# Where the low half of the softmax exponentials is subtracted: GpSimd or VectorE

## The diff under test

The subtraction `plo = p_sb - phi` goes from GpSimd's program to VectorE's, right behind the cast that writes `phi`, with a drain between the two. The wait for the transposes of item i-2, which read the same buffer of `plo`, moves along. GpSimd no longer waits for `phi` and does nothing in the items; the signal `b_plo`, for which TensorE's transposes and ScalarE's later exponentials wait, now comes from VectorE.

```diff
@@ VectorE's program
             e.wait_ge(b_p, i + 1)
             e.tensor_copy(phi[p].ap()[:, 0:n_k], p_sb[p].ap()[:, 0:n_k]
                           ).then_inc(b_phi, 1)
+            if i >= 2:
+                e.wait_ge(b_t2, i - 1)
+            e.drain()
+            e.tensor_tensor(plo[p].ap()[:, 0:n_k], p_sb[p].ap()[:, 0:n_k],
+                            phi[p].ap()[:, 0:n_k], op=OP.subtract
+                            ).then_inc(b_plo, 1)
             e.wait_ge(b_t1, i + 1)
             e.tensor_copy(phiT[p].ap()[:, 0:n_k], psT[0].ap()[:, 0:n_k]
                           ).then_inc(b_e1, 1)
@@ GpSimd's program
         for i, (g, j, s, n_k, first, diag) in enumerate(items):
-            p = (i - first_item[g]) % 2
-            e.wait_ge(b_phi, i + 1)
-            if i >= 2:
-                e.wait_ge(b_t2, i - 1)
-            e.tensor_tensor(plo[p].ap()[:, 0:n_k], p_sb[p].ap()[:, 0:n_k],
-                            phi[p].ap()[:, 0:n_k], op=OP.subtract
-                            ).then_inc(b_plo, 1)
             if i + 1 < first_item[g + 1]:
                 continue
```

## The computation

```python
q = x @ Wq.T + bq; k = x @ Wk.T + bk; v = x @ Wv.T + bv     # x: layernorm of the input
scores = q @ k.T / sqrt(1024)
weights = softmax(where(causal, abs(scores), -inf))         # scores * sign(scores)
x = x_in + (weights @ v) @ Wo.T + bo
# then a second layernorm and a gated feed-forward block:
xr, xk = mix(x, x_prev, mu_r), mix(x, x_prev, mu_k)
x = x + sigmoid(xr @ Wr.T) * (relu(xk @ Wk2.T) ** 2 @ Wv2.T)
```

## Where the time went without the edit

| | us |
|---|---|
| median of 3 timed runs | 5311.87 |
| lowest and highest of them | 5171.24, 5817.15 |
| the profiled execution | 5166.42 |
| its span (slowest core) | 5164.9 |
| TensorE matmuls busy | 4171.0 (81%) |
| VectorE busy | 1572.7 (30%) |
| GpSimd busy | 925.4 (18%) |
| ScalarE busy | 479.4 (9%) |
| chain of waits: TensorE, VectorE, GpSimd | 66%, 12%, 6% |

### Its profile

One profiled execution on the slowest core, in us unless ns is written; L12 is line 12 of the kernel. 1 busy time (PEld: TensorE's weight loads), 2 busy tenths in 40 slices (PEclk: granted clock), 3 DMA queues, 4 the chain that ended last, 5 costly groups with the idle time before them and its releaser, 6 DMA issues.

```text
span 5164.9 us, 65625 instructions; the slowest of 8 cores (5140.7 to 5164.9 us)
## 1 busy us (share of the span) xinstructions
PE 4171.0 (81%) x24576; PEld 2392.0 (46%) x24576; DVE 1572.7 (30%) x3625; ACT 479.4 (9%) x1064; POOL 925.4 (18%) x852
## 2 busy tenths in 40 slices
PE   2999999996658886899867999986737888888888
PEld 1444444442324432444323444432326777777777
DVE  2323333321321222122322222223233434434342
ACT  2000000000000110011110111110011111111111
POOL 4222222221121001100012100000243121121211
PEclk7999999998789997999989999997969999999999
DMA  5111111113323122311306011120231101011010
GB/s 156 61 50 58 62 62 59 45 44 111 85 56 75 33 66 59 72 33 34 79 19 127 16 54 33 37 72 23 27 112 58 50 26 50 34 42 50 26 42 18
DMA packets 187477, 286.00 MB, mean 55 GB/s; under 512 B 19360, under 2 KB 126112, under 8 KB 186656
## 3 DMA queue, kind: packets, MB, share of 16 engines
q1 hardware_dynamic: 102688, 197.89, 13.1%
q10 hardware_dynamic: 50688, 67.13, 3.6%
q0 software_dynamic: 33792, 16.78, 3.0%
HBM read 197.84 MB, written 100.66 MB: 58 GB/s over the span
## 4 chain that ended last, share of the span: by engine, by line
PE 66%; DVE 12%; issue 6%; POOL 6%; DVEq 4%; ACT 3%; DMA 2%; SPq 1%; ACTq 0%; POOLq 0%
PE ps_d L569 3%; PE ps_c L681 3%; PE ps_d L685 3%; PE ps_d L681 3%; PE ps_d L683 3%; PE ps_c L685 3%; PE ps_c L683 3%; PE ps_c L569 3%; PE ps_d L571 3%; PE ps_d L573 3%; POOL plo L1179 2%; PE ps_c L573 2%; PE ps_c L571 2%; PE ps_a L445 2%; PE ps_a L447 2%
## 5 line engine op out<-in xcount | busy, mean ns | idle before, releaser
L1179 POOL TENSOR_TENSOR plo<-p_sb,phi 128x512 bf16<-128x512 f32 (+3 forms) x144 | 154.5, 1073 | 1640.6 <-DVE phi L845 1640.6
L569 PE MATMUL ps_d<-vhiT,phiT 128*128 128x512 bf16 x544 | 224.5, 413 | 55.8 <-DVE ploT L851 55.8
L569 PE MATMUL ps_c<-vhiT,phiT 128*128 128x512 bf16 x512 | 205.1, 400 | 55.6 <-DVE ploT L851 55.6
L1156 POOL TENSOR_TENSOR qk_l<-qk_f,qk_h 128x512 bf16<-128x512 f32 x128 | 147.8, 1154 | 560.5 <-DVE qk_h L776 560.5
L527 PE MATMUL ps_a<-khiT,qhiT 128*128 128x512 bf16 (+2 forms) x576 | 203.1, 357 | 50.6 <-DMA vloT<-svl 47.6
L1215 POOL TENSOR_TENSOR xr_lo<-xrf,xr_hi 128x256 bf16<-128x256 f32 x128 | 86.2, 673 | 825.9 <-DVE xk_hi L954 825.9
L571 PE MATMUL ps_d<-vloT,phiT 128*128 128x512 bf16 x544 | 223.1, 410 | 0.0
L573 PE MATMUL ps_d<-vhiT,ploT 128*128 128x512 bf16 x544 | 221.3, 407 | 0.0
L445 PE MATMUL ps_a<-yT_hi,wq_hi 128*128 128x512 bf16 x256 | 104.9, 410 | 134.3 <-POOL yT_lo L1140 60.3
L528 PE MATMUL ps_b<-kloT,qhiT 128*128 128x512 bf16 (+1 forms) x576 | 212.2, 368 | 0.0
L527 PE MATMUL ps_b<-khiT,qhiT 128*128 128x512 bf16 (+1 forms) x576 | 212.2, 368 | 0.0
(11 more groups left out here) (213 smaller groups left out, 9721.2 us busy)
## 6 DMA issues: line engine op xcount, KB each, us to landing
khiT<-skh SPq DMA_DIRECT2D x160, 128.0 KB, 4.3
kloT<-skl SPq DMA_DIRECT2D x160, 128.0 KB, 4.3
vhiT<-svh SPq DMA_DIRECT2D x80, 256.0 KB, 5.8
vloT<-svl SPq DMA_DIRECT2D x80, 256.0 KB, 6.1
xa<-x SPq DMA_DIRECT2D x32, 512.0 KB, 7.7
sx<-x SPq DMA_DIRECT2D x32, 512.0 KB, 14.0
sx<-at_bk POOLq DMA_DIRECT2D x64, 256.0 KB, 4.7
xin<-sx SPq DMA_DIRECT2D x32, 512.0 KB, 4.3
```

Source lines behind the costliest of these rows:

```text
L569: e.matmul(o, ph, half(vhiT[n % 2], kb, h), start=(kb == 0), stop=False)
L1156: e.tensor_tensor(qk_l[p].ap(), qk_f[p].ap(), qk_h[p].ap(), op=OP.subtract).then_inc(a_qkl, 1)
L1179: e.tensor_tensor(plo[p].ap()[:, 0:n_k], p_sb[p].ap()[:, 0:n_k], phi[p].ap()[:, 0:n_k], op=OP.subtract).then_inc(b_plo, 1)
```

## A guess before measuring

The prediction took TensorE, the last engine, running items in order, as the bound. Its 62.9 us wait for the subtraction, times 0.43 / 0.48, gave 56 us off the profiled 5166.4 us: 5110 us, range 5080 to 5155 us.

## On the chip

Faster: a run takes 1.3% less time than it did.

| | before | after |
|---|---|---|
| median of 3 timed runs, us | 5311.87 | 5100.95 |
| lowest and highest, us | 5171.24, 5817.15 | 5100.35, 5733.43 |
| ratio after / before | | 0.9866, 95% interval 0.9823 to 0.9908 |
| profiled execution, us | 5166.42 | 5100.35 |
| mean span of its 8 cores, us | 5152.6 | 5091.6 |

A forecast was written before the change was run, and what follows sets the result against it.

The forecast's parts named there:

- the base of the sum: Whole kernel: the gain was taken off the profiled execution, 5166.4 - 56 = 5110 us.
- the one item that stood for all: Attention items: one cycle, with TensorE idle 0.48 us before the low transposes, was scaled to 62.9 us in 112 of 144.
- a term that was put at nothing: TensorE's busy time: the forecast counted no saving there, only 56 us of waiting for the subtraction.
- one stop of TensorE: In front of the low transposes: the only stop the change can touch, 62.9 us of waiting over the whole execution.
- The length of the subtraction: On VectorE: 0.693 us against 1.16 us on GpSimd, with 0.2 us allowed for the drain.
- The idle gap of VectorE: Between VectorE's cast and high copy: the added 0.69 us fits and holds up nothing; low transposes follow high ones at once.
- The saving per item: Low copy in the cycle shown: starts near 2967.25 and not at 2967.68, gaining 0.43 us of the 0.48.
- The held-back part: Low copy on VectorE: must wait for the high copy, ending at 2967.24, so only 0.43 of 0.48 us is gained.
- The sum: All items: 62.9 x 0.43 / 0.48 = 56 us, expected to reach the end nearly whole.

## Looking back

### Where the prediction was right, and where it was not

The path and the mechanism were in the main as predicted. What failed is the base of the sum, the one item that stood for all, and a term that was put at nothing.

**The main cause.** The change gained because the low half of the exponentials is ready earlier for TensorE, which used to stop for it between the transposes of the high and of the low half. TensorE's wait for that subtraction fell from 62.9 us in 112 items to 14.0 us in 41, and the attention stage of the profiled core became 59.0 us shorter. Three runs hold it up, to be read against 5100.95 us for the change and 5161.88 to 5168.27 us for the kernel before, run beside them. With the subtraction left on GpSimd but cut to half the columns (0.67 us in place of 1.15), the time was already 5120.0 us. With the change and GpSimd given an equal subtraction of no use, four cores that can be compared took 5083.6 to 5107.9 us, where the change has 5090.6 to 5098.5 us. With the subtraction on VectorE, but behind the copy of the high half, the kernel took 5357.22 us.

**Where the path was.** The prediction put the whole effect into one stop of TensorE, in front of the low transposes. That held for its waits: no other wait of TensorE in attention fell by more than 0.2 us.

**The length of the subtraction.** It was read as 0.693 us from a VectorE subtraction of the same shape elsewhere in the kernel. It took 0.693 us, and it began 0.09 us after the cast, where 0.2 had been allowed.

**The idle gap of VectorE.** The prediction said that the added 0.69 us falls into a gap and "holds up nothing", so that the low transposes follow the high ones at once. This step is right for one kind of item and fails for another. Where TensorE comes to the high transposes straight from the scores, it holds. In 48 items TensorE already stands waiting for the cast; it then starts the high transposes at once and still finds the low half unfinished, and nearly all of the 14.0 us that are left stand there. One such item, of the end of a group in the trace of after:

```profile
2655.93 0.43 DVE L845 CAST phi<-p_sb 128x512 bf16<-128x512 f32 x1 [1.21 <-ACT p_sb L1072]
2656.45 0.69 DVE L850 TENSOR_TENSOR plo<-p_sb,phi 128x512 bf16<-128x512 f32 x1
2656.62 0.59 PE L544 MATMUL ps_t<-c_idb,phi 128*128 128x128 bf16 x4 [6.17 <-DVE phi L845]
2657.31 0.42 DVE L854 COPY phiT<-ps_t 128x512 bf16<-128x512 bf16 x1 [0.16 <-PE ps_t L544]
2657.40 0.59 PE L552 MATMUL ps_t<-c_idb,plo 128*128 128x128 bf16 x4 [0.19 <-DVE plo L850]
```

The change with the subtraction left out altogether took 5081.47 and 5084.08 us: some 18 us is what the subtraction and the waits for it still cost.

**The item that stood for all.** The prediction read one cycle, with a stop of 0.48 us, and scaled it to the 62.9 us. Counted item by item in the trace of before, 39.8 us of them are in those 48 items, about 0.97 us in every second one, and only 23.1 us in 64 items of the kind that was read, 0.33 us in most. An item of either kind in before:

```profile
2643.64 0.38 PE L552 MATMUL ps_t<-c_idb,plo 128*128 128x128 bf16 x4 [0.97 <-POOL plo L1179]
...
2991.69 0.38 PE L552 MATMUL ps_t<-c_idb,plo 128*128 128x128 bf16 x4 [0.33 <-POOL plo L1179]
```

By the same count in after, the second kind has 0.4 us left in all, and the 48 items 14.3 us (0.7 us of these are stops that the waits view does not put down to the subtraction).

**The saving per item.** The forecast was 0.43 us for the cycle that it read, held back by the copy of the high half in front of the low one. From one write of the running output to the next, that cycle went from 12.39 us (2961.41 to 2973.80) to 11.86 us (2924.50 to 2936.36), so 0.53 us. VectorE starts the second copy 0.34 us after the first, where 0.43 had been reckoned; the two overlap at their ends. The held-back part came out as foreseen in sum: TensorE's wait for the low copy rose by 8.0 us (111.4 to 119.4), and 62.9 - 56 = 7 us had been allowed.

**The sum.** It was 56 us, all of it waiting time. Of waiting, 39.4 us went (62.9 less the 14.0 left and less the 8.0 moved to the low copy is 40.9). The other 19.6 us came from TensorE's busy time, a term that the prediction put at nothing. Of these, 11.5 us are the transposes (144.9 to 133.4 us), of which the low ones now start 0.31 us after the high ones, before these end. Another 7.9 us are the value products and the output projection (1032.2 to 1024.3 us), whose matmuls ran shorter; why they did is not shown by a run of its own. A term too large and a term left out nearly cancelled, and that is luck: the mean core gained 61.0 us, and the interval of the timed ratio, 0.9823 to 0.9908, holds the 0.9892 that 56 us of 5166.4 make.

**The base.** The step of the prediction that failed outright is the base of its sum. The forecast of 5110 us was 56 us taken off the profiled execution's 5166.4 us, while the time given for the kernel before was the median of 5171.24, 5311.87 and 5817.15 us. Read against that median, 5110 us says 202 us faster, three times what the change does: it is worth 69 us of 5171.24 us (48 to 92). The measured 5100.95 us is near 5110 because it, like the profiled execution, is close to the lowest time of its kernel, and the median of before is not. A forecast should give the difference with its base: here 56 us or 1.1%, against 1.34% measured.

### What to carry to other kernels

When TensorE stops for a small piece of elementwise work, read when it comes to ask and what the engine that could do the work is waiting for in just that stretch: VectorE stood idle for 1.24 us in front of its next copy, and 0.69 us of work put there cost little, while the same work behind that copy cost 256 us. Before one item is scaled to all, count the waits by kind: here 48 items in which the consumer was waiting already held 39.8 of 62.9 us, and they keep part of it. And do not price a stop of TensorE by its idle time alone: with the work behind the copy, 191 us of added idle time came with 59 us of added busy time, at a granted clock of 0.92 in place of 0.94.

### What the runs showed of the hardware that was not expected

- A GpSimd subtraction of 128x512 took 1.154 us in the kernel before, where VectorE has none beside it, and 1.651 us when a VectorE subtraction had begun 0.05 us before it, both with two inputs in SBUF; VectorE's own went from 0.693 to 0.698 us.
- Where TensorE stopped longer, its matmuls took longer. Those of the value products and the output projection kept it busy for 1011.2 us with the wait for the low half at 1.4 us, 1024.3 us at 14.0 us, 1032.2 us at 62.9 us and 1065.2 us at 216 us; the granted clock of the stage was 0.95, 0.94, 0.94 and 0.92. In the item of after that TensorE enters after 6.17 us of idling, the granted clock was 0.50 at first (1.2 GHz of the two levels) and most value products took 0.63 us each; then it was 1.00 (2.4 GHz) and they took 0.38 us.
- Two copies of 0.42 us that follow each other on VectorE start 0.34 us apart.
